# Rotary partners exchanged in PSUM by a 0/1 matmul, in place of a second projection

## The chip, the cores and the metric

The kernel runs on the 8 cores of one Trainium2 chip, each with 2 of the 16 batch rows. A time is that of the slowest core, in device microseconds, and the figure for a kernel is the median over its runs. Engines: TensorE (PE), VectorE (DVE), ScalarE (ACT), GpSimd (POOL), and SyncE (SP), which issues the loads.

## The reference

Six blocks, each followed by a layer norm over `x + block(x)`: differential attention, a long convolution, a mixture of 8 experts, a 16-head attention with quantised weights, a WKV recurrence, and a linear layer with routed low-rank experts. The change touches the first one and, for one engine's order, the second:

```python
q = (x @ Wq).reshape(B, T, H, 2 * DH)      # D=256, T=128, H=16, KV=4, DH=16
k = (x @ Wk).reshape(B, T, KV, 2 * DH)
v = (x @ Wv)
o1 = x1 * c - x2 * s                       # _rope: x1, x2 even and odd columns
o2 = x1 * s + x2 * c
a1 = softmax(q1 @ k1.T * scale + mask); a2 = softmax(q2 @ k2.T * scale + mask)
out = (a1 - lam * a2) @ v
```

The convolution needs all products `k[i] * v[j]` of the channels of a head (context products below).

## The kernel before

Each core loads one wide array `p0_in` in pieces (`P0_PARTS`, `P0_LOADS`, issued by `load`): weight tiles w0 (for K), w1 to w4 (for Q, four heads each), w5 (for V), the two batch rows of x transposed, and the cosine and sine tables. All matrices are float32.

Ten **items** (5 tiles for each of 2 batches) are projected. Item i is tile `i % 5` of batch `i // 5`: items 0 and 5 are K, the others Q. For each, `project` (L347) makes two halves side by side in one PSUM bank, four matmuls of 128x128: the columns themselves, and the same columns in partner order (even and odd exchanged), from weights that were loaded twice in the two orders. `rotate` on VectorE multiplies the first half by the cosine in place (L299) and the second by the signed sine into `rot` (L300), and `add` sums the two into K or Q (L306). Items alternate between banks 6 and 7.

Eight **units** follow (one head in each of 4 groups, times two softmaxes, for a batch): unit k reads Q item `5 * (k // 4) + k % 4 + 1` and the masked keys `kz`, which `mask_keys` on ScalarE makes from K by two copies (L312), for the second batch behind unit 2's exponentials. TensorE writes the causal mask (`pe_causal`, L507, which waits for unit k-2's exponentials) and adds the scores (`pe_scores`, L523); VectorE finds the maxima (`dve_max`, L442); ScalarE makes the exponentials (L435), POOL scales them (L415), VectorE takes the difference (L495), TensorE turns it (L534) inside unit k+4's scores.

The order on each engine is written by hand: a table `items` says behind which unit an item is projected and rotated. TensorE begins with matmuls on a tile of ones (`keep_clock`, L2003), which compute nothing that is used. The context products (`pool_pairs_upper` L750, `pool_pairs_lower` L756) stand on POOL between its scalings, the first four ahead of them.

Of the kernel before, what the change touches and what calls it, by code (L numbers as in the profile page):

```python
# [15 lines left out]
P = 128  # L16
# [16 lines left out]
P0_PARTS = [("w0", 4 * P), ("x0", 2 * T), ("w1", 4 * P), ("tables", 2 * T + 2), ("w2", 4 * P), ("w3", 4 * P), ("w4", 4 * P),  # L33
# [3 lines left out]
P0_LOADS = [(0, P0_AT["w1"]), (P0_AT["tables"], P0_AT["w2"]), (P0_AT["w1"], P0_AT["tables"]),  # L37
            (P0_AT["w2"], P0_AT["w3"]), (P0_AT["w3"], P0_AT["x1"]), (P0_AT["x1"], P0_SIZE)]
TABLES_LANDED = 1
W_LANDED = [0, 2, 3, 4, 4, 5]  # L40
X1_LANDED = 5
# [180 lines left out]
def projections0(nc, m, env, inp):  # L222
# [9 lines left out]
    EARLY = 3  # L232
# [9 lines left out]
    w = [part(f"w{n}", DT * 2 * P).rearrange("p (k c) -> p k c", k=DT) for n in range(NW)]  # L242
    w.append(part(f"w{NW}", DT * P).rearrange("p (k c) -> p k c", k=DT))
# [7 lines left out]
    proj_ps = [bank[6], bank[7]]  # L251
    v_ps = bank[7]
# [7 lines left out]
    roped = m.sem("p0_roped")  # L260
    added = m.sem("p0_added")
# [53 lines left out]
    def dve_first(dve):  # L315
        for i in range(EARLY):
            rotate(dve, i)
            add(dve, i)

# [4 lines left out]
    def pool_const(pool):  # L324
        causal, ident_b = env["causal"], env["ident_b"]
# [5 lines left out]
        pool.wait_ge(const, 4)  # L331
# [5 lines left out]
    def project(pe, i):  # L337
# [4 lines left out]
        if i >= 2:  # L342
            pe.wait_ge(added, i - 1)
        for half in range(2):
            c = slice(half * P, (half + 1) * P)
            for dt in range(DT):
                last = nc.tensor.matmul(proj_ps[i % 2][:, half * T:(half + 1) * T], w[n][:, dt, c], xT[b][:, dt, :],  # L347
                                        start=(dt == 0), stop=(dt == DT - 1))
        last.then_inc(projected, 1)

    def project_values(pe):
        pe.wait_ge(landed[W_LANDED[NW]], 16)
        pe.wait_ge(added, ITEMS)
        for b in range(B):
            for dt in range(DT):
# [5 lines left out]
    items = {0: [3], 1: [4], 2: [5, 6], 3: [7], 4: [8], 5: [9]}  # L361
# [3 lines left out]
                pool_const=pool_const, project=project, project_values=project_values, items=items, early=EARLY,  # L365
# [3 lines left out]
def heads0(nc, m, env, p0):  # L369
# [131 lines left out]
    def pe_causal(pe, k):  # L501
        if k == 0:
            pe.wait_ge(env["const"], 6)
# [1428 lines left out]
def program(nc, inp, out):  # L1932

    with ExitStack() as whole:
# [27 lines left out]
        with ExitStack() as layer0:  # L1962
# [45 lines left out]
        def _(sp):  # L2008
# [7 lines left out]
            pr["load"](sp, 5)  # L2016
# [27 lines left out]
        def _(pool):  # L2044
# [100 lines left out]
        def _(dve):  # L2145
# [3 lines left out]
            for k in range(h0["units"]):  # L2149
                if k == 7:  # L2150
                    h0["dve_turn"](dve, 3)
                h0["dve_max"](dve, k)
                for i in pr["items"].get(k, []):
                    pr["rotate"](dve, i)
                    pr["add"](dve, i)
# [66 lines left out]
        def _(pe):  # L2222
# [5 lines left out]
            keep_clock(12)  # L2228
            pr["project"](pe, 0)
            h0["pe_causal"](pe, 0)  # L2230
            pr["project"](pe, 1)
            h0["pe_causal"](pe, 1)
            pr["project"](pe, 2)
            for k in range(h0["units"]):
                if k >= 2:
                    h0["pe_causal"](pe, k)
                h0["pe_scores"](pe, k)
# [165 lines left out]
```

## Time and profile before

| | |
|---|---|
| median of 3 runs | 196.38 us (196.03 to 196.67) |
| the profiled execution | 196.6 us, with a span of 194.8 us on core 0 |
| spans of the 8 cores | 193.4 to 194.8 us |
| busy on core 0 | PE 182.8, DVE 152.7, ACT 112.6, POOL 110.3 us |
| moved by DMA | 29.87 MB |

The span runs from a core's first instruction to its last; the execution's time is longer than the slowest span by what lies around it. Busy time counts work, not waiting, and a matmul in float32 shows as two records. An engine that is less busy than another can still be the one waited for in one stretch.

### The profile page before, as it was taken

To read this page: it belongs to the slowest core of one execution; us is meant where nothing else is said; L and a number is where in the kernel's file an instruction comes from. 1 tells how busy PE (TensorE), PEld (TensorE's weight loads), DVE (VectorE), ACT (ScalarE), POOL (GpSimd) and SP (SyncE) were. 2 spreads that over 40 slices of the span, in tenths; PEclk is the share of its full clock that TensorE was granted. 3 is DMA by queue.
4 is the path that set the end of the run, shared out by engine and by line. 5 is a ranking of instruction groups with operands and counts; after the bars stand their busy time and mean duration, and the time that the engine had idled before them with its cause. 6 is when DMAs were issued, how large, how long until landed. Compare 5 with 4: busy or idle time off the path is not lost.

```text
span 194.8 us, 4136 instructions; the slowest of 8 cores (193.4 to 194.8 us)
## 1 busy us (share of the span) xinstructions
PE 182.8 (94%) x1344; PEld 162.5 (83%) x1346; DVE 152.7 (78%) x399; ACT 112.6 (58%) x390; POOL 110.3 (57%) x123
## 2 busy tenths in 40 slices
PE   7998999999988999999998899999999999999990
PEld 7866565679976999999978789999999999887780
DVE  0367989947597387998677899999999967688864
ACT  2249988965594443344605868876888666327020
POOL 3065688932146899559413576677667772125222
PEclk9999999999999999999999999999999999999998
DMA  5981899998000799999104879899800000000001
GB/s 144 228 253 24 183 255 311 343 325 295 11 2 5 149 297 367 297 276 282 66 0 165 229 212 188 297 318 214 300 30 3 2 2 3 0 0 0 3 0 54
DMA packets 18133, 29.87 MB, mean 153 GB/s; under 512 B 2720, under 2 KB 7104, under 8 KB 18112
## 3 DMA queue, kind: packets, MB, share of 16 engines
q1 hardware_dynamic: 18112, 29.60, 52.3%
q8 instruction: 11, 0.18, 0.4%
q14 instruction: 10, 0.08, 0.1%
HBM read 29.31 MB, written 0.29 MB: 152 GB/s over the span
## 4 chain that ended last, share of the span: by engine, by line
PE 78%; DVE 10%; DMA 3%; issue 2%; ACT 2%; POOL 2%; SPq 1%; POOLq 0%; DVEq 0%
PE scores L104 22%; PE bank L1473 6%; PE scores L93 6%; PE scores L523 5%; PE bank L1062 5%; PE bank L347 3%; DMA p_in<-in_p_in 3%; PE bank L1463 3%; PE scores L1444 3%; PE scores L771 3%; PE bank L804 2%; PE scores L682 2%; PE scores L1062 2%; DVE ln_stats L145 2%; PE bank L534 2%
## 5 line engine op out<-in xcount | busy, mean ns | idle before, releaser
L1238 POOL TENSOR_TENSOR a_w_lo<-a_w_full,a_w_hi 128x512 fp32r<-128x512 f32 x16 | 21.2, 1324 | 6.9 <-ACT a_w_hi L1228 6.9
L435 ACT ACTIVATE a_probs<-scores,a_negmax 128x128 f32<-128x128 f32 x64 | 22.5, 383 | 2.7 <-DVE a_negmax L442 2.7
L909 POOL TENSOR_TENSOR m_w_lo<-m_w_raw,m_w_hi 128x1024 fp32r<-128x1024 f32 x8 | 19.1, 2387 | 5.3 <-ACT m_w_hi L901 5.2
L202 POOL TENSOR_TENSOR ln_rstd<-ln_var_eps,minus_half 128x1 f32<-128x1 f32 x12 | 6.6, 550 | 26.7 <-DVE ln_var_eps L153 26.7
L1310 POOL TENSOR_TENSOR a_normed<-a_probs,a_recip 128x256 f32<-128x256 f32 x16 | 11.4, 710 | 16.9 <-DVE a_recip L1371 16.9
L415 POOL TENSOR_TENSOR a_scaled<-a_probs,a_factor 128x1024 f32<-128x1024 f32 (+1 forms) x8 | 16.6, 2074 | 6.8 <-DVE a_factor L487 6.7
L1331 ACT ACTIVATE a_probs<-scores,a_negmax 128x128 f32<-128x128 f32 x32 | 11.5, 363 | 13.7 <-DVE a_negmax L1360 13.7
L950 ACT ACTIVATE m_act_g<-scores 128x256 f32<-128x256 f32 x16 | 6.1, 383 | 18.1 <-PE scores L104 14.7
L1246 POOL TENSOR_TENSOR a_wv_lo<-a_wv_full,a_wv_hi 128x256 fp32r<-128x256 f32 x16 | 14.4, 902 | 0.0
L435 ACT ACTIVATION_READ_ACCUMULATOR a_probs<-scores,a_negmax 128x1 f32 x64 | 14.3, 223 | 0.0
L104 PE MATMUL scores<-XTh,a_w_hi 128*128 128x256 f32 x64 | 14.0, 300 | 0.0
L104 PE MATMUL scores<-XTh,m_w_hi 128*128 128x256 f32 x64 | 13.7, 296 | 0.0
L104 PE MATMUL scores<-XTh,a_w_lo 128*128 128x256 f32 x64 | 12.7, 281 | 0.0
L104 PE MATMUL scores<-XTl,a_w_hi 128*128 128x256 f32 x64 | 12.7, 280 | 0.0
L104 PE MATMUL scores<-XTl,m_w_hi 128*128 128x256 f32 x64 | 12.6, 278 | 0.0
L104 PE MATMUL scores<-XTh,m_w_lo 128*128 128x256 f32 x64 | 12.6, 278 | 0.0
L1270 DVE TENSOR_TENSOR a_o_lo<-a_o_full,a_o_hi 128x256 fp32r<-128x256 f32 x16 | 12.5, 780 | 0.0
L2003 PE MATMUL scores<-ones 128*128 128x128 f32 x72 | 11.4, 321 | 1.1 <-DVE sign L2147 1.1
L442 DVE TENSOR_REDUCE a_negmax<-scores 128x8 f32<-128x1024 f32 x8 | 9.8, 1224 | 3.3 <-PE scores L523 3.0
L1062 PE MATMUL bank<-m_w_down,m_hid 128*128 128x256 f32 x48 | 11.8, 382 | 0.2 <-DVE m_acc L1016 0.2
L347 PEld LDWEIGHTS bank<-p_in 128*128 128x128 f32 x80 | 9.7, 191 | 2.7 <-issue 2.0
L2003 PEld LDWEIGHTS scores<-ones 128*128 128x128 f32 x72 | 10.8, 236 | 1.1 <-DVE sign L2147 1.1
(266 smaller groups left out, 602.2 us busy)
## 6 DMA issues: line engine op xcount, KB each, us to landing
a_w_raw<-in_a_w SPq DMA_DIRECT2D x10, 512.0 KB, 6.9
m_w_raw<-in_m_w SPq DMA_DIRECT2D x8, 512.0 KB, 15.6
a_w_more<-in_a_w SPq DMA_DIRECT2D x6, 512.0 KB, 6.9
a_o_raw<-in_a_wo SPq DMA_DIRECT2D x10, 256.0 KB, 6.2
c_toep<-c_rows_dram SPq DMA_DIRECT2D x1, 2048.0 KB, 13.4
m_w_down<-in_m_down SPq DMA_DIRECT2D x8, 256.0 KB, 14.8
a_wv_raw<-in_a_wv SPq DMA_DIRECT2D x4, 512.0 KB, 7.7
a_wv_more<-in_a_wv SPq DMA_DIRECT2D x4, 512.0 KB, 8.5
```

Source lines behind the costliest of these rows:

```text
L93: last = nc.tensor.matmul(out, lhs[i](n), rhs[k](n), start=(i == k == n == 0), stop=(i == 1 and n == tiles - 1))
L104: last = nc.tensor.matmul(out, weights[i](n), x[k](n), start=(i == k == n == 0), stop=(k == 1 and n == tiles - 1))
L347: last = nc.tensor.matmul(proj_ps[i % 2][:, half * T:(half + 1) * T], w[n][:, dt, c], xT[b][:, dt, :], start=(dt == 0), stop=(dt == DT - 1))
L415: nc.gpsimd.tensor_tensor(scaled[:, u % 2, 0:n, :], probs[:, u % 3, 0:n, :], factor[:, u % 2, 0:n].unsqueeze(2).broadcast_to([P, n, T]), A ...
L435: nc.scalar.activation(probs[:, k % 3, r, :], s_all[k % 2][:, r * T:(r + 1) * T], ACT.Exp, bias=negmax[:, k % 2, r:r + 1], accum_out=sums[ ...
L909: nc.gpsimd.tensor_tensor(w_lo[:, e % RING, :, :], w_raw[:, e, :, :], w_hi[:, e % RING, :, :].bitcast(F32), ALU.subtract).then_inc(wlo_don ...
L1062: last = nc.tensor.matmul(out_ps[e % 2][b][:, 0:D], hid[:, e % HRING, ht, tokens(b)], w_down[:, e, ht, :], start=(ht == 0), stop=(ht == HT ...
L1238: nc.gpsimd.tensor_tensor(w_lo[:, h % RING, :, :], w_full[:, h % 2, :, :], w_hi[:, h % RING, :, :].bitcast(F32), ALU.subtract).then_inc(wl ...
L1246: nc.gpsimd.tensor_tensor(wv_lo[:, c % 2, dt, :], wv_full[:, dt, :], wv_hi[:, c % 2, dt, :].bitcast(F32), ALU.subtract).then_inc(wvlo_done, 1)
L1270: nc.vector.tensor_tensor(o_lo[:, h % RING, :], o_full[:, h % 2, :], o_hi[:, h % RING, :].bitcast(F32), ALU.subtract).then_inc(olo_done, 1)
L1473: last = nc.tensor.matmul(out_ps[b][:, 0:D], hd[:, k % RING, tokens(b)], o[:, k % RING, :], start=(k == 0 and at == 0), stop=(k == N - 1 a ...
L2003: nc.tensor.matmul(banks[bank][:, 0:P], env["ones"][:, :], env["ones"][:, :], start=True, stop=True)
```

## The change

The second half of the projection is gone, with the weights in partner order. The loads shrink to 2 x 128 columns a tile and are five, not six; the tables come with w1. VectorE now multiplies the projected item by the sine first (into `rot`) and by the cosine in place. Then TensorE adds `swap.T @ rot` onto it, where `swap` is a 128x128 matrix of zeros and ones that exchanges neighbours (`swap_partners`, new), and VectorE copies the sum out of PSUM into K or Q (`add`). `swap` is made on POOL, by a fill and a selection. Items 4 and 5 go to banks 4 and 5, and items are projected earlier; a second table, `landed_items`, says behind which unit an item is exchanged and copied. There are 10 fill matmuls at the start, not 12. On POOL the products of the second context half for batch 0 move ahead of the first scaling, and those for batch 1 change places.

```diff
-P0_PARTS = [("w0", 4 * P), ("x0", 2 * T), ("w1", 4 * P), ("tables", 2 * T + 2), ("w2", 4 * P), ("w3", 4 * P), ("w4", 4 * P),
+P0_PARTS = [("w0", 2 * P), ("x0", 2 * T), ("tables", 2 * T + 2), ("w1", 2 * P), ("w2", 2 * P), ("w3", 2 * P), ("w4", 2 * P),
             ("x1", 2 * T), ("w5", 2 * P)]
+P0_LOADS = [(0, P0_AT["tables"]), (P0_AT["tables"], P0_AT["w2"]), (P0_AT["w2"], P0_AT["w3"]),
+            (P0_AT["w3"], P0_AT["x1"]), (P0_AT["x1"], P0_SIZE)]
+W_LANDED = [0, 1, 2, 3, 3, 4]
...
-    proj_ps = [bank[6], bank[7]]
+    PLACES = [6, 7, 6, 7, 4, 5, 6, 7, 6, 7]
+    proj_ps = [bank[n] for n in PLACES]
+    def read_by(i):
+        return max((j + 1 for j in range(i) if PLACES[j] == PLACES[i]), default=0)
...
-        nc.vector.tensor_tensor(ps[:, 0:T], ps[:, 0:T], trig[:, 0, :], ALU.mult).then_inc(roped, 1)
-        nc.vector.tensor_tensor(rot[:, i % 2, :], ps[:, T:2 * T], trig[:, 1, :], ALU.mult).then_inc(roped, 1)
+        nc.vector.tensor_tensor(rot[:, i % 2, :], ps[:, 0:T], trig[:, 1, :], ALU.mult).then_inc(roped, 1)
+        nc.vector.tensor_tensor(ps[:, 0:T], ps[:, 0:T], trig[:, 0, :], ALU.mult).then_inc(roped, 1)
...
-        dve.wait_ge(roped, 2 * i + 2)
+        dve.wait_ge(swapped, i + 1)
-        nc.vector.tensor_tensor(out, proj_ps[i % 2][:, 0:T], rot[:, i % 2, :], ALU.add).then_inc(added, 1)
+        nc.vector.tensor_copy(out, proj_ps[i][:, 0:T]).then_inc(added, 1)
...
     def dve_first(dve):
-        for i in range(EARLY):
+        for i in range(2):
             rotate(dve, i)
+        for i in range(2):
             add(dve, i)
+        rotate(dve, 2)
...
+        if read_by(i) > 0:
+            pe.wait_ge(added, read_by(i))
+        if PLACES[i] == 5:
+            pe.wait_ge(lam, 4)
+        for dt in range(DT):
+            last = nc.tensor.matmul(proj_ps[i][:, 0:T], w[n][:, dt, :], xT[b][:, dt, :],
+                                    start=(dt == 0), stop=(dt == DT - 1))
+    def swap_partners(pe, i):
+        if i == 0:
+            pe.wait_ge(env["const"], 6)
+        pe.wait_ge(roped, 2 * i + 2)
+        nc.tensor.matmul(proj_ps[i][:, 0:T], env["swap"][:, :], rot[:, i % 2, :], start=False, stop=True,
+                         skip_group_check=True).then_inc(swapped, 1)
...
-    items = {0: [3], 1: [4], 2: [5, 6], 3: [7], 4: [8], 5: [9]}
+    items = {0: [3, 4], 1: [5, 6], 2: [7], 3: [8], 4: [9]}
+    landed_items = {0: [2], **{k + 1: items[k] for k in items}}
...
             cv["pool_rows"](pool)
+            cv["pool_pairs_upper"](pool, 1, 0)
+            cv["pool_pairs_lower"](pool, 1, 0)
...
-                if k in (1, 3):
-                    cv["pool_pairs_upper"](pool, 1, k // 2)
-                if k in (2, 4):
-                    cv["pool_pairs_lower"](pool, 1, k // 2 - 1)
+                if k == 2:
+                    cv["pool_pairs_lower"](pool, 1, 1)
+                if k == 3:
+                    cv["pool_pairs_upper"](pool, 1, 1)
...
-            keep_clock(12)
+            keep_clock(10)
```

TensorE before, from the first projection (item 0 in bank6) to the scores of unit 0:

```order
L347 MATMUL bank6<-p0_in 128x128 [waits p0_landed0]
L347 MATMUL bank6<-p0_in 128x128 x3
L507 MATMUL scores0<-causal,ident_b 128x512 [waits const]
L507 MATMUL scores0<-causal,ident_b 128x512
L347 MATMUL bank7<-p0_in 128x128 [waits p0_landed2]
L347 MATMUL bank7<-p0_in 128x128 x3
L507 MATMUL scores1<-causal,ident_b 128x512 x2
L347 MATMUL bank6<-p0_in 128x128 [waits p0_added,p0_landed3]
L347 MATMUL bank6<-p0_in 128x128 x3
L523 MATMUL scores0<-p0_kz,p0_Q 128x256 [waits p0_added,p0_kz_done]
L523 MATMUL scores0<-p0_kz,p0_Q 128x256
L523 MATMUL scores0<-p0_kz,p0_Q 128x256 [waits a0_scored] x2
```

TensorE after, from the first projection to the scores of unit 1:

```order
L357 MATMUL bank6<-p0_in 128x128 [waits p0_landed0]
L357 MATMUL bank6<-p0_in 128x128
L526 MATMUL scores0<-causal,ident_b 128x512 [waits const]
L526 MATMUL scores0<-causal,ident_b 128x512
L365 MATMUL bank6<-p0_rot,swap 128x128 [waits p0_roped,const]
L357 MATMUL bank7<-p0_in 128x128 [waits p0_landed1]
L357 MATMUL bank7<-p0_in 128x128
L526 MATMUL scores1<-causal,ident_b 128x512 x2
L365 MATMUL bank7<-p0_rot,swap 128x128 [waits p0_roped]
L357 MATMUL bank6<-p0_in 128x128 [waits p0_added,p0_landed2]
L357 MATMUL bank6<-p0_in 128x128
```

...and behind the scores of unit 0, up to the scores of unit 1:

```order
L365 MATMUL bank6<-p0_rot,swap 128x128 [waits p0_roped]
L293 MATMUL bank5<-p0_lam_prod,ones 128x2 [waits p0_lam]
L357 MATMUL bank7<-p0_in 128x128 [waits p0_added,p0_landed3]
L357 MATMUL bank7<-p0_in 128x128
L357 MATMUL bank4<-p0_in 128x128 [waits p0_landed3]
L357 MATMUL bank4<-p0_in 128x128
L542 MATMUL scores1<-p0_kz,p0_Q 128x256 [waits p0_added,p0_kz_done]
```

Each item has half as many projection matmuls, and a matmul that reads `p0_rot` (the exchange) stands behind them and waits for VectorE; the second projection waits for it in the queue. Item 4 is now projected ahead of unit 1, and unit 1's scores need item 2, whose exchange stands behind unit 0's.

VectorE before, items 0 to 2 and the maxima of unit 0:

```order
L299 TENSOR_TENSOR bank6<-bank6,p0_in 128x128 [waits p0_landed1,p0_projected]
L300 TENSOR_TENSOR p0_rot<-bank6,p0_in 128x128
L306 TENSOR_TENSOR p0_K<-bank6,p0_rot 128x128 [waits p0_roped]
L299 TENSOR_TENSOR bank7<-bank7,p0_in 128x128 [waits p0_projected]
L300 TENSOR_TENSOR p0_rot<-bank7,p0_in 128x128
L306 TENSOR_TENSOR p0_Q<-bank7,p0_rot 128x128 [waits p0_roped]
L299 TENSOR_TENSOR bank6<-bank6,p0_in 128x128 [waits p0_added,p0_projected]
L300 TENSOR_TENSOR p0_rot<-bank6,p0_in 128x128
L306 TENSOR_TENSOR p0_Q<-bank6,p0_rot 128x128 [waits p0_roped]
L442 TENSOR_REDUCE a0_negmax<-scores0 128x8 [waits a0_scored]
```

VectorE after, from item 0 to the copy of item 2:

```order
L303 TENSOR_TENSOR p0_rot<-bank6,p0_in 128x128 [waits p0_landed1,p0_projected]
L304 TENSOR_TENSOR bank6<-bank6,p0_in 128x128
L303 TENSOR_TENSOR p0_rot<-bank7,p0_in 128x128 [waits p0_projected]
L304 TENSOR_TENSOR bank7<-bank7,p0_in 128x128
L310 COPY p0_K<-bank6 128x128 [waits p0_swapped]
L310 COPY p0_Q<-bank7 128x128 [waits p0_swapped]
L303 TENSOR_TENSOR p0_rot<-bank6,p0_in 128x128 [waits p0_added,p0_projected]
L304 TENSOR_TENSOR bank6<-bank6,p0_in 128x128
L461 TENSOR_REDUCE a0_negmax<-scores0 128x8 [waits a0_scored]
L310 COPY p0_Q<-bank6 128x128 [waits p0_swapped]
```

The copy of K stands behind the rotation of item 1, and item 2's copy behind the maxima of unit 0, where its sum stood ahead of them.

## Rows read from the trace of the kernel before

**Rows 1.** Spans of two cores and their granted TensorE clock.

```profile
core 0: 194.8 us, clock 0.997
...
core 7: 194.1 us, clock 0.994
```

**Rows 2.** Timeline of TensorE, core 4: start, duration, line, operands, records.

```profile
6.33 1.38 PE L347 MATMUL bank<-p_in 128*128 128x128 f32 x8
```

**Rows 3.** Timeline of TensorE, core 0, from its first matmul on.

```profile
1.05 5.22 PE L2003 MATMUL scores<-ones 128*128 128x128 f32 x24 [1.05 <-DVE sign L2147]
...
6.11 1.06 PE L347 MATMUL bank<-p_in 128*128 128x128 f32 x8
...
8.33 0.59 PE L507 MATMUL scores<-causal,ident_b 128*128 128x512 bf16 x2
9.02 1.16 PE L347 MATMUL bank<-p_in 128*128 128x128 f32 x8
10.11 0.48 PE L523 MATMUL scores<-p_kz,p_Q 32*128 32x256 f32 x2
```

**Rows 4.** The same of core 7.

```profile
5.26 1.06 PE L347 MATMUL bank<-p_in 128*128 128x128 f32 x8
...
9.95 0.70 PE L523 MATMUL scores<-p_kz,p_Q 32*128 32x256 f32 x4
```

**Rows 5.** Busy time by stretch, core 0: each engine's us, clock, DMA.

```profile
16.00:36.00 20.00, 19.84 (x134) 12.23 (x134) 17.56 (x44) 17.83 (x99) 16.49 (x12) 1.00 0.82 220
```

**Rows 6.** Chain of waits, core 0: start, us, what.

```profile
2.58 6.39 DMA p_in<-in_p_in
...
11.63 1.24 DVE a_negmax L442
...
12.89 2.91 ACT a_probs L435 x16
...
17.65 1.98 PE bank L347 x16
...
20.07 1.42 PE scores L523 x8
21.49 1.09 PE bank L347 x8
...
23.00 0.63 PE scores L523 x4
...
29.74 0.63 PE scores L523 x4
```

**Rows 7.** DMA issues: the third load; size, us to landing.

```profile
p_in<-in_p_in SPq DMA_DIRECT2D x1, 256.0 KB, 4.5
```

**Rows 8.** Timeline, core 0: item 0 on VectorE, its masked keys on ScalarE.

```profile
7.21 0.30 DVE L299 TENSOR_TENSOR bank<-bank,p_in 128x128 f32<-128x128 f32 x1 [6.19 <-PE bank L347]
...
7.41 0.28 DVE L300 TENSOR_TENSOR p_rot<-bank,p_in 128x128 f32<-128x128 f32 x1
...
7.73 0.29 DVE L306 TENSOR_TENSOR p_K<-bank,p_rot 128x128 f32<-128x128 f32 x1
8.05 0.69 ACT L312 ACTIVATE p_kz<-p_K,p_in 128x128 f32<-128x128 f32 x2 [6.04 <-DVE p_K L306]
```

**Rows 9.** VectorE's groups, 24 to 36 us: busy us, mean ns.

```profile
L446 DVE COPY a_diffT<-bank 128x512 f32<-128x512 f32 x4 | 2.6, 651 | 0.0
...
L322 DVE COPY V<-bank 128x256 f32<-128x256 f32 x1 | 0.4, 415 | 0.0
```

**Rows 10.** Timeline of ScalarE, core 0.

```profile
15.64 0.40 ACT L435 ACTIVATE a_probs<-scores,a_negmax 128x128 f32<-128x128 f32 x1
...
21.70 0.73 ACT L312 ACTIVATE p_kz<-p_K,p_in 128x128 f32<-128x128 f32 x2
```

**Rows 11.** Timeline of POOL, core 0.

```profile
9.72 1.04 POOL L750 TENSOR_TENSOR c_pairs<-c_C 128x512 f32<-128x512 f32 x1 [7.10 <-DMA c_C<-in_c_ctx]
...
16.48 1.90 POOL L415 TENSOR_TENSOR a_scaled<-a_probs,a_factor 128x1024 f32<-128x1024 f32 x1 [3.44 <-DVE a_factor L487]
```

More of the change, by code:

```diff
@@ L240, in part @@
         return p0_in[:, at[name]:at[name] + n]
-    w = [part(f"w{n}", DT * 2 * P).rearrange("p (k c) -> p k c", k=DT) for n in range(NW)]
-    w.append(part(f"w{NW}", DT * P).rearrange("p (k c) -> p k c", k=DT))
+    w = [part(f"w{n}", DT * P).rearrange("p (k c) -> p k c", k=DT) for n in range(NW + 1)]
     xT = [part(f"x{b}", DT * T).rearrange("p (k t) -> p k t", k=DT) for b in range(B)]
@@ L260, in projections0 @@
     roped = m.sem("p0_roped")
+    swapped = m.sem("p0_swapped")
     added = m.sem("p0_added")
@@ L330, in pool_const @@
         nc.gpsimd.memset(ident_b[:, :], 0.0).then_inc(const, 1)
-        pool.wait_ge(const, 4)
+        nc.gpsimd.memset(swap[:, :], 0.0).then_inc(const, 1)
+        pool.wait_ge(const, 5)
+        nc.gpsimd.affine_select(out=swap[:, :].rearrange("p (c a) -> p c a", a=2),
+                                in_=swap[:, :].rearrange("p (c a) -> p c a", a=2), compare_op=ALU.not_equal, fill=1.0,
+                                base=-1, pattern=[[-2, P // 2], [1, 2]], channel_multiplier=1).then_inc(const, 1)
         nc.gpsimd.affine_select(out=causal[:, :, :], in_=causal[:, :, :], compare_op=ALU.is_ge, fill=-1e38,
@@ L341, in project @@
             pe.wait_ge(landed[X1_LANDED], 16)
[L342 to L348, printed above, removed]
-        last.then_inc(projected, 1)
+        if read_by(i) > 0:
[5 more added lines that the diff above has]
+                                    start=(dt == 0), stop=(dt == DT - 1))
+        last.then_inc(projected, 1)
+    def swap_partners(pe, i):
[4 more added lines that the diff above has]
+                         skip_group_check=True).then_inc(swapped, 1)
     def project_values(pe):
         pe.wait_ge(landed[W_LANDED[NW]], 16)
-        pe.wait_ge(added, ITEMS)
+        pe.wait_ge(added, ITEMS - 1)
         for b in range(B):
@@ L502, in pe_causal @@
         if k == 0:
-            pe.wait_ge(env["const"], 6)
+            pe.wait_ge(env["const"], 8)
         for h in range(2):
@@ L2152, in _ @@
                 h0["dve_max"](dve, k)
+                for i in pr["landed_items"].get(k, []):
+                    pr["add"](dve, i)
                 for i in pr["items"].get(k, []):
                     pr["rotate"](dve, i)
-                    pr["add"](dve, i)
                 if k == 6:
@@ L2237, in _ @@
                 h0["pe_scores"](pe, k)
+                for i in pr["landed_items"].get(k, []):
+                    pr["swap_partners"](pe, i)
                 if k == 0:
@@ L2312, in rope_rows @@
 def rope_rows(w, kv, rep):
-    import numpy as np
     c = w.reshape(D, kv, rep, 2, DH0)
-    partner = c[..., np.arange(DH0) ^ 1]
-    tiles = []
-    for j in range(rep):
-        tiles += [c[:, :, j].reshape(D, P), partner[:, :, j].reshape(D, P)]
-    return tiles
+    return [c[:, :, j].reshape(D, P) for j in range(rep)]
 def head_rows(w):
@@ L2341 @@
     d = np.arange(P) % DH0
-    sign = np.where(d % 2 == 0, -1.0, 1.0).astype(np.float32)
+    sign = np.where(d % 2 == 0, 1.0, -1.0).astype(np.float32)
     rows = np.arange(P) // (2 * DH0)
@@ L2347, in own_rows @@
         return m.reshape(DT, P, -1).swapaxes(0, 1).reshape(P, -1)
-    w0 = [np.concatenate(tiles, axis=1) for tiles in [wk] + [wq[2 * j:2 * j + 2] for j in range(REP0)]] + [a["L0_attn_Wv"]]
+    w0 = wk + wq + [a["L0_attn_Wv"]]
     p0_parts = {f"w{n}": own_rows(w) for n, w in enumerate(w0)}
```

19 lines of the change are left out of this document (9 added, 10 removed).

## The prediction

> **What bounds the kernel now.** I read the spans of the cores first. Core 0 is the slowest, and a core's span follows the moment at which its first score matmul starts: 10.11 and 9.95 us on cores 0 and 7, with spans of 194.8 and 194.1 [rows 1, 3, 4]. What lies behind that moment takes 184.7 and 184.1 us. So a microsecond won ahead of the first scores should come out at the end. Next, the stretches: between 16 and 36 us, the attention rounds, TensorE is busy 19.84 of 20 us and VectorE 17.56, ScalarE 17.83 [rows 5]. TensorE is the bound there, with two engines close behind. Last, the chain of waits. It starts with the load that brings the weights of item 2 (issued 2.58, there 6.39 later), goes through the scores of unit 0, one reduction and eight exponentials (2.91 us), and from 17.65 on it is TensorE without a pause [rows 6]. TensorE itself was busy nearly up to that load: it waited 0.1 us on core 0 (the masks of 8.33 last 0.59, the projection starts at 9.02 [rows 3]).
>
> **The start, term by term (core 0).** Twelve fill matmuls run from 1.05 until 6.11, at 0.42 us each: two records a matmul, 24 records in 5.06 us [rows 3]. A projection's eight records take 1.06 [rows 3]. So the fills run at the lower of TensorE's two levels (1.2 GHz) and the projection at the higher. The granted clock reads 1.00 in this stretch, so the level is seen from the durations. On core 4 the first projection still took 1.38, on core 7 it began at 5.26 [rows 2, 4]: the rise comes at another moment on every core, and late on the slow ones.
> With ten fills the first projection starts at 1.05 + 10 x 0.42 = 5.3. Its load shrinks from 384 to 256 KB and is the first issued; the third load, behind 769 KB, took 4.5 us to land [rows 7], so a first of 256 KB is there by 5.3. Two matmuls at the low rate cost 0.85, and 0.15 until their end is seen: 6.3.
> Then a hand-off that is new: VectorE multiplies twice. The second op starts 0.20 after the first and lasts 0.30 [rows 8]: 0.5, to 6.8. TensorE exchanges the partners by one matmul. No row has one alone. Lower bound 0.27, a quarter of the 1.09 that four cost in a stream [rows 6]; upper bound 0.50, two records of 0.25 end to end, which nothing in the rows needs. I take 0.40: 1.16 for eight records that start cold after a wait, less six steps of 0.126 ((1.16 - 0.28) / 7) [rows 3]. That gives 7.2.
> Item 1: projection 0.6 (half of 1.16), 7.8; two multiplications, 8.3. Only now does VectorE copy K out of PSUM, as the copy stands behind the second rotation. For the copy, 256 columns take 0.415 and 512 take 0.651 [rows 9], which carries on to 0.30 for 128. K is there at 8.5, against 8.02 before [rows 8], and ScalarE makes the masked keys in 0.69 [rows 8]: 9.2. On TensorE: exchange 8.35 to 8.75, projection of item 2 (whose weights now come third, 641 KB deep, so about as late as the third load before, not the fourth, which came at 8.97) until 9.3. Scores of unit 0 at 9.3, not 10.11: **-0.8 us** (bounds -0.3 with exchanges of 0.5 and slow hand-offs; -1.2 with a clock that has risen early). Core 4, a late riser [rows 2], loses some 0.15 of it. The 0/1 matrix costs POOL a fill and a selection of 128x128; a full product of 128x512 takes it 1.04 [rows 11], so both together take less, and nobody needs the matrix before 6.8 or the masks' constant before 6, with POOL otherwise idle until 9.72.
> The Trainium skill ("VectorE: DVE Perf Modes", the errata section) puts a PSUM-to-SBUF op at 120 cycles plus a cycle per element at 0.96 GHz, an estimate of 0.26 us for the copy; with it the start would be 0.04 shorter than with the row.
>
> **The rounds.** Per item TensorE loses four matmuls in a stream (1.09) and gains two (0.55 to 0.6) and one (0.27 to 0.4): 0.1 to 0.27 less, and never more. In the old clock, with scores of unit 0 where they were:
> Unit 1 gets later. Item 2 is copied out only after the reduction of unit 0 (11.63 + 1.24 + 0.30, less 0.1, since an op starts that much before the one ahead of it ends [rows 6, 8]: 13.1). Eight records of scores take 1.42 and the maxima 1.24 [rows 6], so the exponentials of unit 1 start at about 15.85, not 15.64 [rows 10]. That delay is covered: scores of unit 2 wait for the exponentials of unit 0 (15.80) and reach their end at 17.65 as before. What is queued behind the copy on VectorE is two rotations, then the reduction of unit 1; all end before 16.
> Unit 3: before, two full projections (1.98) lay between 17.65 and its mask [rows 6]. Now two exchanges and one short projection, 1.2. The exponentials of unit 1 end at 18.8, the mask takes 0.42 (from 21.49 + 1.09 to 23.00 [rows 6]), so scores start at 19.3 and not 20.07: -0.8.
> Unit 4: its scores wait for the second batch's masked keys, which ScalarE makes behind the exponentials of unit 2, 21.70 to 22.43 [rows 10]. Nothing there moved. So 22.5, not 23.00: -0.5. Here ScalarE becomes the bound: exponentials of unit 3 start at 22.45, before even the scores of unit 4.
> Unit 6: a round takes 3.37 (two from 23.00 to 29.74 [rows 6]), of which projection and mask are 1.52, so unit 4's scores with the turn in them take 1.85. Its reduction ends at 22.5 + 1.85 + 1.25 = 25.6, exponentials 25.65 to 28.5, the mask behind them, scores at 28.8 and not 29.74: -0.9. Unit 7's reduction follows at -0.9.
> VectorE: an item's three ops take 0.81 from first to last [rows 8]; without the wait of the sum for the product ahead of it they take 0.2 + 0.2 + 0.3, so it gains 0.1 a round. POOL's moved products (1.04 for an upper half, some 0.6 for a lower of half the size) go into its wait before 16.48, which the page gives as 3.44 us [rows 11]; without that cover they would cost 1.6 (also [rows 11]). Its first scaling comes 0.9 later, but the difference made from it is needed only in unit 4.
> Sum for the rounds **-0.85** (bounds -0.3: only the streamed matmuls count and the hand-offs eat the rest; -1.3: 0.27 for five items). Behind unit 7 no instruction changes, and I let the shift pass.
> The profiled execution takes 196.6 for a span of 194.8, 0.2 above the median of 196.38. -0.8 - 0.85 = -1.65 makes 194.95 of the first and **194.7** of the median.
>
> **Rivals.**
> A, both terms hold: 194.7, own range 194.1 to 195.4. Chance 0.53.
> B, one term is eaten. For it: every item now crosses from VectorE to TensorE and back, and VectorE is 88% busy in the rounds [rows 5]; with 0.15 more per crossing the rounds gain nothing. Or the start gives only its two fills on the cores that matter. Against: from unit 3 on an item has a whole round of slack. -0.8: 195.6. Chance 0.18.
> C, the change does not move the end: the attention output and the convolution behind it have hand-offs of their own, and the shift is lost in them or in the next loads. The spans of two cores follow their first scores to within 0.6, which speaks against it: 196.3. Chance 0.12.
> D, more than I count: without the early wait for weights (core 7 starts its first projection at 5.26, 0.85 ahead of core 0, but its scores only 0.16 ahead [rows 3, 4]) and with the clock up early, the start gives 1.2 and the rounds 1.3: 193.9. Chance 0.11.
> E, slower: TensorE's clock rises late. Between 5.3 and 9.3 it now pauses twice for VectorE, by my sum 0.1 and 0.15 us, and its exchanges are single matmuls with a start of their own, where before it had no pause until 8.92 [rows 3]. If it stays at 1.2 GHz until the scores of unit 0 are done, some 3.3 us of matmuls cost 55 to 100% more (0.42 against 0.27 a matmul [rows 3, 6]), +1.8 to +3.3, less the 1.65: 197.2. It decides from about 1.7 us of lost time. Against: core 4 rose at about 6.5, and until 6.8 the new order has hardly a pause. Another way to the same side, reductions late by 0.3 in each of eight rounds, would need 2.4 us that VectorE's own sum doesn't show. Chance 0.06.
> The rule behind E is in the Trainium skill ("TensorE: Matmul & The Clock Gate", the clock gate's part): the low level is the default, and sustained activity releases it. By it, fewer fills and more pauses are a risk; the late rise on core 4 bears out that it does not come at once.
>
> **Numbers.** A measurement of this kernel tells about 0.3% (0.6 us) from no change. A, B and D are faster, less a part of B: 0.78. C and that part are the same: 0.16. E is slower: 0.06. The range from 193.8 to 196.1 takes in A, B and D.
>
> **What would show it.** First scores on core 0 near 9.3 and within 0.3 of each other on cores 0 and 4; no wait for the loads ahead of them; exchanges of 0.3 to 0.4; unit 1's scores waiting for item 2's copy, by 0.1 or less; unit 4's for the masked keys; in the rounds a chain that runs through ScalarE, not TensorE alone; the tail behind the first scores 0.85 shorter. It is wrong if first scores come after 9.8, if the second projection takes over 0.8 (clock), or if reductions wait for copies round after round.

## The result

| | before | after |
|---|---|---|
| median | 196.58 us (20 runs) | 196.01 us (20 runs) |
| ratio | | 0.9969 (0.9961 to 0.9976) |
| the profiled execution | 196.6 us | 195.98 us |
| spans of the 8 cores | 193.4 to 194.8 us | 192.6 to 194.2 us |

The kernel became faster by 0.3%, some 0.6 us: inside the range, and a third of the 1.65 us of the sum. (Executions in which one half of the chip ran at a lower clock, or which took over 1.5% longer than the fastest of the same kernel, are left out of the ratios, here and below, but for kernel 4.)

Spans of cores 0 and 7 after, against [rows 1]:

```profile
core 0: 193.9 us, clock 0.999
...
core 7: 194.2 us, clock 0.991
```

The slowest core is now core 7. TensorE on core 0 after, against [rows 3], from behind the fills; start, duration, line, operands, records, and what idle time stood before them:

```profile
5.48 0.77 PE L357 MATMUL bank<-p_in 128*128 128x128 f32 x4
6.09 0.59 PE L526 MATMUL scores<-causal,ident_b 128*128 128x512 bf16 x2
6.94 0.46 PE L365 MATMUL bank<-p_rot,swap 128*128 128x128 f32 x2 [0.25 <-DVE bank L304]
7.23 0.61 PE L357 MATMUL bank<-p_in 128*128 128x128 f32 x4
7.68 0.59 PE L526 MATMUL scores<-causal,ident_b 128*128 128x512 bf16 x2
8.43 0.49 PE L365 MATMUL bank<-p_rot,swap 128*128 128x128 f32 x2 [0.16 <-DVE bank L304]
8.76 0.64 PE L357 MATMUL bank<-p_in 128*128 128x128 f32 x4
9.39 0.48 PE L542 MATMUL scores<-p_kz,p_Q 32*128 32x256 f32 x2
```

VectorE there, against [rows 8]: the two multiplications of item 0, the copy of K, and further on the copy of item 2.

```profile
6.29 0.29 DVE L303 TENSOR_TENSOR p_rot<-bank,p_in 128x128 f32<-128x128 f32 x1 [5.28 <-PE bank L357]
6.50 0.29 DVE L304 TENSOR_TENSOR bank<-bank,p_in 128x128 f32<-128x128 f32 x1
...
8.29 0.28 DVE L310 COPY p_K<-bank 128x128 f32<-128x128 f32 x1
...
12.03 0.28 DVE L310 COPY p_Q<-bank 128x128 f32<-128x128 f32 x1
```

The wait for the weights of item 2 is gone, and two short waits for VectorE stand in front of the exchanges. First scores come at 9.39, not 10.11. Then the rounds (16 to 36 us, core 0), against [rows 5]:

```profile
16.00:36.00 20.00, 18.93 (x119) 10.53 (x119) 17.64 (x45) 18.31 (x100) 15.37 (x11) 1.00 0.91 269
```

TensorE has 0.91 us less to do there and waits now, ScalarE is busy 0.48 longer. The chain of waits of core 0 after, against [rows 6], shows where:

```profile
10.85 0.42 PE bank L365 x2
11.27 0.31 PE bank L293 x2
11.58 1.09 PE bank L357 x8
12.67 0.68 PE scores L542 x4
...
13.35 0.74 PE scores L542 x4
14.09 0.64 PE bank L365 x4
14.73 0.89 PE bank L357 x8
15.62 0.43 PE scores L526 x2
16.05 0.68 PE scores L542 x4
...
16.74 0.75 PE scores L542 x4
...
17.51 1.24 DVE a_negmax L461
...
18.77 1.22 ACT a_probs L454 x7
...
20.07 1.62 ACT a_probs L454 x9
21.69 0.59 ACT p_kz L316 x2
...
22.32 0.70 PE scores L542 x4
...
24.31 1.24 DVE a_negmax L461
...
25.57 0.86 ACT a_probs L454 x5
...
26.53 1.97 ACT a_probs L454 x11
...
28.54 0.39 PE scores L526
```

From the first scores on to unit 2 it is TensorE alone, with exchanges and projections of four later items between the units. Behind the maxima of unit 2 it crosses to ScalarE: exponentials of unit 2, masked keys, and only then the scores of unit 4. The last rows are the maxima and exponentials of unit 4 and the mask of unit 6.

The best measure of the rounds is how long after the maxima of unit 0 those of a later unit start; that leaves the start out, and the 8 cores agree in it within 0.05 us (unit 1 before: 0.2). Read from VectorE's timeline, core 0, in us; the last three kernels come below:

| maxima of unit | 1 | 2 | 3 | 4 | 5 | 6 | 7 |
|---|---|---|---|---|---|---|---|
| before | 2.51 | 6.06 | 9.89 | 13.30 | 16.67 | 20.04 | 23.45 |
| after | 3.23 | 6.62 | 9.56 | 13.42 | 16.56 | 19.96 | 23.38 |
| item 6 projected twice | 3.23 | 7.06 | 10.00 | 13.84 | 16.99 | 20.37 | 23.79 |
| item 7 projected twice | 3.23 | 6.62 | 10.01 | 13.40 | 16.55 | 19.92 | 23.34 |
| later items, other banks | 3.06 | 6.23 | 9.61 | 13.17 | 16.32 | 19.71 | 23.12 |

The rounds as a whole gave 0.07 us. The first scores, 9.12 to 10.29 over the cores before (mean 9.77), are at 8.48 to 9.67 (mean 9.17): 0.62 on the last core, 0.60 in the mean. Nearly the whole result is the start.

### The profile page after: what moved, and what is told of

The parts are those of the page before. It is cut to its first block, busy times and chain, and to the rows that moved or that the text cites. A ratio compares the mean times of both kernels' runs of the same rounds, so it can differ in the third digit from the quotient of the medians.

```text
span 194.2 us, 4092 instructions; the slowest of 8 cores (192.6 to 194.2 us)
## 1 busy us (share of the span) xinstructions
PE 181.2 (93%) x1322; PEld 159.8 (82%) x1322; DVE 152.1 (78%) x399; ACT 112.1 (58%) x390; POOL 111.1 (57%) x125
## 4 chain that ended last, share of the span: by engine, by line
PE 79%; DVE 11%; ACT 4%; issue 2%; POOL 2%; POOLq 0%; DVEq 0%
PE scores L104 22%; PE scores L93 6%; PE bank L1492 6%; PE bank L1081 5%; PE scores L542 4%; PE bank L1482 3%; PE scores L1463 3%; ACT a_probs L454 3%; PE scores L2023 3%; PE scores L790 3%; PE bank L357 2%; PE bank L823 2%; PE scores L701 2%; PE scores L1081 2%; DVE ln_stats L145 2%
## 5 line engine op out<-in xcount | busy, mean ns | idle before, releaser
L1232 DVE TENSOR_TENSOR a_w_full<-a_w_raw 128x512 f32<-128x512 f32 x10 | 12.0, 1200 | 0.0
L2023 PE MATMUL scores<-ones 128*128 128x128 f32 x68 | 10.8, 320 | 1.1 <-DVE sign L2168 1.1
L542 PE MATMUL scores<-p_kz,p_Q 32*128 32x256 f32 x64 | 11.4, 426 | 0.4 <-ACT p_kz L316 0.2
```

The lines of the kernel that those rows point to most:

```text
L542: nc.tensor.matmul(banks[h][:, i * 2 * T:(i + 1) * 2 * T], Q[c, b, j, :], kz[c, b, :, :].rearrange("p r s -> p (r s)"), start=False, stop= ...
L1232: nc.vector.tensor_tensor(w_full[:, h % 2, :, :], w_raw[h % RAW][:, :, 0, :], w_raw[h % RAW][:, :, 1, :], ALU.mult)\
L2023: nc.tensor.matmul(banks[bank][:, 0:P], env["ones"][:, :], env["ones"][:, :], start=True, stop=True)
```

## The experiments

Fourteen kernels; a ratio is to the kernel before, run beside them on the same chip. Edits are to the changed kernel unless said otherwise.

**1. The changed kernel again.** No edit.

> The changed kernel once more, as the base for the other runs of this call: ratio 0.997 to the kernel before. Scores of unit 0 start 0.6 to 0.7 us earlier on the cores where the clock rises late; from there to the maxima of unit 7 the distance is the same as before to 0.1 us (23.45 before, 23.38 after on core 0, from maxima 0 to maxima 7).

Measured: 0.9976 (0.9958 to 0.9993), on a chip where the kernel before took 198.83. The gain is there on another chip too.

**2. Item 6 projected twice, 3. item 7 projected twice.**

```diff
-        for dt in range(DT):
-            last = nc.tensor.matmul(...)
+        for _ in range(2 if i == 6 else 1):      # the other kernel: i == 7
+            for dt in range(DT):
+                last = nc.tensor.matmul(...)
```

> The two matmuls of item 6's projection are done twice (0.55 us more on TensorE, ahead of the scores of unit 2; same result). Theory 1: the maxima of unit 2 and all that follows come 0.5 us later, ratio 0.9995. Theory 2: the rounds are bound by hand-offs or by ScalarE, TensorE has room: 0.1 us at most, 0.997.

> The same for item 7, whose projection stands between the scores of units 2 and 3. Theory 1: the maxima of unit 3 come 0.5 us later, but unit 4 waits for the masked keys that ScalarE makes behind the exponentials of unit 2, so from the maxima of unit 4 on nothing is lost: 0.997. A third theory (TensorE bounds every round, as before the change): 0.5 us later to the end, 0.9995, like the run with item 6.

Measured: item 6 twice 0.9995 (0.998 to 1.001), item 7 twice 0.9976 (0.9963 to 0.999). The table above has what matters. Four records more of item 6, which stands ahead of the scores of unit 2, moved unit 2 and every unit behind it by 0.4 us, and the end as well: 0.9995 against 0.9976 is 0.4 us, though the two intervals overlap, and from the first scores to the end of the span the cores take 186.55 in the mean, against 186.11 with item 7 twice. In the chain of that kernel (core 0), where the changed kernel has eight records in 0.89:

```profile
15.03 1.34 PE bank L358 x12
```

The same work one unit later moved unit 3 by 0.45 and unit 4 not at all. So units 2 and 3 are bound by TensorE's own work, unit 4 by what hangs on unit 2, and behind unit 3 there is slack: nothing that follows waits for it.

**4. Later items.** The same work, dealt out later:

```diff
-    items = {0: [3, 4], 1: [5, 6], 2: [7], 3: [8], 4: [9]}
+    items = {0: [3], 1: [4, 5], 2: [6, 7], 3: [8], 4: [9]}
```

> Item 4 is projected one unit later (not ahead of the scores of unit 1), item 6 likewise (not ahead of the scores of unit 2), item 7 with it. Theory 1 (the gain of the rounds was given back because projections were moved ahead of the scores of units 1 and 2, where TensorE is what the maxima wait for): the maxima of unit 2 come 0.33 us sooner after those of unit 0, and as the masked keys of the second batch hang on the exponentials of unit 2, the whole rest comes 0.3 us sooner, ratio 0.9953 to before. Theory 2 (the hand-offs between VectorE and TensorE eat the gain in every round): nothing or a loss, as the number of hand-offs is the same and item 6 is handed over later, 0.997 or above.

Measured: 1.0804 (1.0764 to 1.0843), 8% slower; the profiled execution took 210.1 us, the other six 211.7 to 215.5. On four cores (0, 3, 4 and 5) it did up to unit 2 what was expected (3.07, 6.23), then not.
```profile
21.71 0.83 PE L357 MATMUL bank<-p_in 128*128 128x128 f32 x4 [0.97 <-DVE p_Q L310]
```

```profile
20.00:22.00 2.00, 1.03 (x8) 0.84 (x7) 1.70 (x4) 2.00 (x11) 2.00 (x2) 1.00 0.87 213
22.00:24.00 2.00, 2.00 (x10) 0.94 (x8) 1.37 (x5) 2.00 (x13) 0.94 (x2) 0.53 0.84 212
24.00:40.00 16.00, 15.78 (x57) 8.84 (x54) 7.72 (x18) 7.30 (x41) 7.68 (x6) 0.50 0.99 334
40.00:50.00 10.00, 10.00 (x41) 6.11 (x41) 5.49 (x16) 5.82 (x30) 5.59 (x3) 0.53 0.37 130
50.00:60.00 10.00, 9.97 (x71) 8.36 (x70) 6.25 (x39) 5.53 (x19) 2.26 (x3) 1.00 0.00 0
```

Item 8 shares bank 6 with item 6, which now lands too late; TensorE waits 0.97 us for the copy. Right behind that wait the granted clock falls to the lower level (1.2 GHz) and stays there for about 27 us (0.50, and 0.53 in the mean of 40 to 50). The edit had made a bank conflict that was overlooked; the price is the clock's, not the wait's.

The bank is not the whole of it. All eight cores wait 0.96 or 0.97 us for it, and the clock falls behind the wait on five (0, 3, 4, 5 and 7; core 4 is back within 7 us) and not on 1, 2 and 6. Those three and core 7 had lost it already between 12 and 14 us (0.61 to 0.92 in that stretch), with no wait over 0.25 us ahead, so that their unit 2 came at 7.83 to 9.68.

**5. Later items, other banks.** The same table, and `PLACES = [6, 7, 6, 4, 6, 7, 4, 5, 6, 7]`, so that no projection waits for a bank.

> The items of the changed kernel dealt later among the units, as in the run with later items ({0: 3, 1: 4 and 5, 2: 6 and 7, 3: 8, 4: 9}), but with item 7 in bank 4's place and items 8 and 9 in banks long free, so that no projection waits for a copy. If it was the one wait of about 1 us for item 6's bank, and the clock that fell behind it, that made the run before 8% slower: no clock below full after 20 us, maxima of unit 2 still 0.4 earlier against those of unit 0 than in the changed kernel (9.2 for 9.6), and 0.2 to 0.4 left of it from unit 4 on; ratio to the kernel before 0.995 to 0.996. If it was the lesser work of TensorE in the first units that let the clock fall, it falls here as well and the ratio is above 1.03.

Measured: 1.0175 (1.0151 to 1.0199). In the profiled execution, the fastest of its seven (199.54 us), the first theory holds on seven cores of eight, whose spans are 192.7 to 193.2; in each of the others four to seven cores are over 195. Their maxima (last line of the table) are 0.39 earlier at unit 2 than in the changed kernel and 0.25 from unit 4 on. On core 5 (span 197.7) the clock fell all the same:

```profile
10.00:12.00 2.00, 1.98 (x14) 1.38 (x12) 1.07 (x1) 0.31 (x2) 2.00 (x4) 1.00 0.98 308
12.00:14.00 2.00, 1.76 (x9) 0.90 (x9) 0.80 (x4) 1.97 (x12) 1.96 (x4) 0.68 0.25 45
14.00:20.00 6.00, 5.95 (x24) 3.52 (x22) 2.69 (x8) 4.10 (x24) 1.83 (x1) 0.50 0.68 144
```

Both theories were half right: the rounds are set as the first says, and the clock can fall without a long wait ahead of it (the longest on this core is 0.25 us). One core decides the time of eight.

**6. Later items, and the first three in turn.**

```diff
+    PLACES = [6, 7, 4, 6, 7, 4, 6, 5, 7, 6]
...
+    items = {0: [3], 1: [4, 5], 2: [6, 7], 3: [8], 4: [9]}
+    landed_items = {k + 1: items[k] for k in items}
...
     VectorE: rotate 0, add 0, rotate 1, rotate 2, add 1, add 2
     TensorE: project 0, masks, exchange 0, project 1, project 2, exchange 1, exchange 2
```

> The same later items with the first three items rotated and added in turn (VectorE's order: multiply 0, add 0, multiply 1, multiply 2, add 1, add 2), unit 1's causal matmul put where TensorE waits for item 0's multiplications, and the exchanges of items 1 and 2 behind the projections of both. If TensorE's own work ahead of the scores of unit 2 is what held the rounds: scores of unit 0 some 0.1 earlier than in the changed kernel, the maxima of unit 2 6.0 to 6.1 behind those of unit 0 (6.6 in the changed kernel), and from unit 4 on 0.4 to 0.6 less than there; ratio 0.993 to 0.995. If ScalarE's chain of masked keys and exponentials sets the rounds by itself, the maxima of unit 4 on are where the changed kernel has them (13.4, 16.6) and the ratio stays at 0.997.

Measured: 0.9967 (0.9956 to 0.9978). On six cores maxima of unit 2 come at 6.06, as before the change, unit 4's at 13.01 and unit 7's at 22.95: the arrangement takes 0.4 us off the rounds. Unit 2 now waits on these six cores for the exponentials of unit 0, by 0.66 to 0.88 us, as it did before the change (0.66); core 4:

```profile
15.02 0.39 PE L527 MATMUL scores<-causal,ident_b 128*128 128x512 bf16 x1 [0.66 <-ACT a_probs L455]
```

From there to the scores of unit 4 its chain is TensorE's alone, and behind the maxima of unit 4 it goes through ScalarE. But on cores 0 and 1 the clock fell here too, for some 3 us (core 0):

```profile
12.00:14.00 2.00, 1.95 (x10) 1.34 (x9) 1.35 (x4) 1.92 (x11) 1.74 (x4) 0.62 0.34 69
14.00:16.00 2.00, 1.78 (x8) 1.38 (x8) 1.49 (x7) 2.00 (x13) 0.00 (x0) 0.52 0.00 0
16.00:18.00 2.00, 1.95 (x13) 1.10 (x13) 0.65 (x4) 1.78 (x11) 1.59 (x1) 1.00 0.68 172
```

which cost them 0.75 us (unit 4 at 13.77), more than the 0.4. Core 4, with the same busy time up to 12 us (1.98 of 2.00 from 10 to 12), kept it. The time is no better than that of the changed kernel.

**7. The old loads.** Sizes and order as before (w tiles of 4 x 128 columns, tables third), only half of each tile used.

> The changed kernel with the first loads of the size and in the order that they had before (the weights' part for the exchanged columns is loaded and not used). If the smaller loads gave part of the start: first projection and scores of unit 0 0.2 to 0.4 later on all cores, the distances of the later units' maxima from those of unit 0 unchanged within 0.1, ratio 0.998 to 0.999. If the fills ahead of the first projection set the start by themselves, nothing moves: 0.997.

Measured: 1.0163 (1.0121 to 1.0206); neither theory had it. Five cores are as the second expects: first scores 8.59 to 9.69, as with the smaller loads (8.48 to 9.67), and distances unchanged. On the other three (0, 3 and 5) TensorE waits 0.59, 0.60 and 0.71 us for the third load, and there the clock falls behind the wait. It falls 2.2 to 3.1 us after the end of the wait, with TensorE busy again. Core 3 (span 199.0), TensorE and then its stretches:

```profile
8.86 0.71 PE L357 MATMUL bank<-p_in 128*128 128x128 f32 x4 [0.60 <-DMA p_in<-in_p_in]
```

```profile
10.00:12.00 2.00, 1.95 (x11) 1.27 (x9) 1.08 (x2) 0.03 (x1) 2.00 (x3) 0.82 0.84 224
12.00:20.00 8.00, 7.95 (x30) 5.50 (x30) 4.23 (x15) 5.74 (x32) 2.43 (x5) 0.50 0.52 135
```

**8, 9, 10. The fills: 12, 8 and 6 for 10.** `keep_clock(10)` becomes `keep_clock(12)`, `(8)`, `(6)`.

> The changed kernel with the 12 fills of the kernel before instead of its 10. If the fills set the first projection: it starts 0.3 to 0.4 later and so do all later maxima, ratio 0.999. If the first load sets it, as on the cores whose load lands late, it moves less than 0.1 on those cores and the ratio stays at 0.997.

> The changed kernel with 8 fills for 10. If the fills only delay the first projection: it begins up to 0.5 earlier where its load has landed, ratio 0.995 to 0.997. If they are what keeps the clock up through the thin stretch up to 10 us: single cores fall to half the clock between 9 and 16 us, as with the old loads, and the ratio is above 1.01.

> The changed kernel with 6 fills for its 10. With 8 the first projection began at 4.63 at the latest and no core fell below full clock. If fills only delay the projection: the first projection begins up to 0.8 earlier, ratio 0.990 to 0.992. If the first load is reached now (256 KB, 3 to 4.5 us): 0 to 0.4 earlier than with 8 fills and uneven between cores, ratio 0.992 to 0.994. If the clock needs the fills: first projections of 1.4 us and over, or single cores at half clock behind 9 us, ratio 0.997 and above.

**11. The kernel before with 10 fills.** `keep_clock(12)` becomes `keep_clock(10)` in the kernel before.

> The kernel before with 10 fills for its 12, and nothing else. If fewer fills alone gave the start of the changed kernel: first projection and scores of unit 0 some 0.5 earlier, ratio 0.997, as the changed kernel with 12 fills measured 0.999. If the loads of the kernel before (its third load lands near 9.0) hold the first scores anyway: the projection begins earlier but the scores of unit 0 move by less than 0.2 on most cores, ratio 0.999 to 1.000, with a longer wait of TensorE for the third load. If that longer wait lets the clock fall, as it did on three cores of the changed kernel with the old loads: ratio above 1.01 with granted clocks of 0.96 to 0.98 on single cores.

Measured, with the first scores from TensorE's timeline of each core:

| | ratio | first scores, mean (latest) of 8 cores |
|---|---|---|
| before, 12 fills | 1 | 9.77 (10.29) |
| before, 10 fills | 1.0000 (0.9982 to 1.0017) | 9.78 (10.21) |
| changed, 12 fills | 0.9991 (0.9981 to 1.0000) | 9.63 (10.23) |
| changed, 10 fills | 0.9969 (0.9961 to 0.9976) | 9.17 (9.67) |
| changed, 8 fills | 0.9934 (0.9921 to 0.9947) | 8.60 (9.14) |
| changed, 6 fills | 0.9958 (0.9941 to 0.9974) | 8.28 (8.92) |

The first scores are those of one execution for each kernel, and the moment at which the clock rises differs from core to core: the first projection of the kernel before starts between 5.26 and 6.34. From that spread a mean is good to 0.1 or 0.2, an estimate; the ratios rest on all executions.

With the fills left at 12 the changed kernel is not told apart from the one before. Each two fills less bring the first scores forward by 0.5 us, until at 6 the first load is met (waits of 0.27 and 0.29 on cores 2 and 4) and the projections themselves run slowly. With 6 the slowest core's span is still shorter than with 8 (193.2 against 193.5), but the execution is longer than its slowest span by 2.5 to 2.8 us, against 1.8 to 1.9 with 8; what takes that time the traces don't show.

In the kernel before, two fewer bring nothing on the mean, and in four executions of six they cost 5 us. Its core 3:

```profile
7.47 0.59 PE L507 MATMUL scores<-causal,ident_b 128*128 128x512 bf16 x2
9.12 1.16 PE L347 MATMUL bank<-p_in 128*128 128x128 f32 x8 [1.05 <-DMA p_in<-in_p_in]
10.21 1.39 PE L523 MATMUL scores<-p_kz,p_Q 32*128 32x256 f32 x6
```

Cores 0 and 3 wait for the third load, and on core 3 the clock fell after it (0.50 from 12 to 24 us, span 200.0). The other six start the projection by 5.5 and do part of it at the lower level (eight records in 1.20 to 1.87, for 1.06 at the higher), so they win little. Four of its six executions took 201.7 to 202.4; the ratio is of the other two. The clock did not fall with 8 or 6 fills in the changed kernel, so fewer fills alone do not make it fall. The slowest core with 8 fills, core 4 until its first scores:

```profile
4.63 1.06 PE L357 MATMUL bank<-p_in 128*128 128x128 f32 x4
5.48 1.06 PE L526 MATMUL scores<-causal,ident_b 128*128 128x512 bf16 x2
6.37 0.77 PE L365 MATMUL bank<-p_rot,swap 128*128 128x128 f32 x2
6.93 0.65 PE L357 MATMUL bank<-p_in 128*128 128x128 f32 x4
...
9.14 1.24 PE L542 MATMUL scores<-p_kz,p_Q 32*128 32x256 f32 x6
```

Real work runs at the lower level until about 6.9 here (four records in 1.06, then in 0.65) and the engine comes to the higher one all the same: here a fill does nothing that the projection would not do.

**12. GpSimd's products at their old places.**

```diff
-            cv["pool_pairs_upper"](pool, 1, 0)
-            cv["pool_pairs_lower"](pool, 1, 0)
...
-                if k == 2:
-                    cv["pool_pairs_lower"](pool, 1, 1)
-                if k == 3:
-                    cv["pool_pairs_upper"](pool, 1, 1)
+                if k in (1, 3):
+                    cv["pool_pairs_upper"](pool, 1, k // 2)
+                if k in (2, 4):
+                    cv["pool_pairs_lower"](pool, 1, k // 2 - 1)
```

> The changed kernel with the convolution's products on GpSimd put back at their old places. If they are hidden, as the forecast has it: nothing moves, ratio 0.997 as for the changed kernel, all distances of maxima within 0.05. If the moved products clear GpSimd for the first scaling: first scaling and every unit behind it later by up to 0.4, ratio 0.998 to 0.999.

Measured: 0.9966 (0.9953 to 0.9979), maxima within 0.03 of the changed kernel's. Hidden, as forecast.

**13. Kernel 6 with 12 fills, 14. kernel 6 with 8.**

> The kernel with later items and the three first items rotated in turn, with 12 fills for 10. There two of eight cores fell to half the clock from 12.7 to 16 us. If it was that its first units' work follows too few fills: no core falls below full clock, first projection 0.5 later, distances of the maxima as on its undisturbed cores (6.06, 13.0, 16.15), ratio 0.997. If the fall has nothing to do with the fills: single cores fall again, ratio 0.999 or more.

> The kernel with later items and the first items rotated in turn, with 8 fills for 10. If the fall of the clock on single cores (2 of 8 with 10 fills, none in the profile with 12) comes with fewer fills: half clock on two cores or more near 12 us, ratio 0.997 and above. If it comes at random with this order of the units: in the profile none to two cores, ratio 0.993 to 0.997. If it comes with neither: first scores 0.9 earlier and unit 4 on 0.4 less behind them than in the changed kernel, ratio 0.991.

Measured: 1.0020 (1.0005 to 1.0036) and 0.9937 (0.9918 to 0.9955). In both profiles no core loses the clock in the rounds, and all 16 have the short distances (unit 2 6.06, unit 7 22.95). But with 12 fills the time is worse than the 0.997 that was expected without a fall of the clock. The profiled execution (196.41) is the best of its six. Four others took 197.1 to 197.2, each with one to three cores at 195.1 to 195.5 and granted clocks of 0.989 or 0.990, which the two fallen cores of kernel 6 have as well (0.989 and 0.990). So the clock probably falls there too, whatever the fills; no trace was kept that shows it. With 8 fills it isn't told apart from the plain kernel with 8 fills, where 0.4 us less was expected: its latest first scores are at 9.43 (core 2) and not 9.14. So the best version is the changed kernel with 8 fills, 0.66% below the one before, or kernel 14, as good within the interval.

## Why the prediction was wrong

**The rounds, -0.85: this term failed**, at the sentence that the delay of unit 1 "is covered" and the scores of unit 2 "reach their end at 17.65 as before". It took the exponentials of unit 0 for what unit 2 waits for and didn't add up TensorE's own work ahead of it, which the order of the changed kernel had laid open: items 3 and 4 are projected and exchanged, and 5 and 6 projected, before unit 2 is scored. Unit 1 has the same fault: its scores don't wait for item 2's copy, which is done at 12.31, but stand in TensorE's queue until 12.67, and its maxima came 0.72 later, where the sum has about 0.4. Row by row of the chain after: 0.42 + 0.31 + 1.09 + 1.42 + 0.64 + 0.89 + 0.43 + 1.43 (the last scores) = 6.63 from the end of unit 0's scores, where the sum had 6.02 (11.63 to 17.65, [rows 6]). The table has it: 6.06 before, 6.62 after. Item 6 twice shows that it is this queue: work put into it comes out whole. The later items take 0.39 of it away, and in kernel 6, where the queue is shorter still, unit 2 is back at 6.06 and waits for the exponentials of unit 0, as the sum had assumed.

**Unit 3, -0.8, came as -0.33, and unit 4, -0.5, as +0.12**: both less the 0.56 of unit 2, so the gains counted behind it (0.89 and 0.44) were right in size. Unit 4's was bound by masked keys on ScalarE as forecast (item 7 twice moves it by nothing), but "nothing there moved" was false: these stand behind the exponentials of unit 2. **Units 6 and 7, -0.9,** came as -0.08 and -0.07, which less the 0.56 of unit 2 is -0.64 and -0.63; the remaining 0.26 was lost between units 4 and 6. From the scores of unit 4 to those of unit 6 the sum had 6.3 us, the chain after has 6.61 (22.32 to 28.93): 1.99 for scores and turn (1.85 in the sum), 2.93 for the exponentials (2.85), 0.43 up to the scores behind the mask (0.3, though the same sum takes 0.42 at unit 3). Even kernel 6, without the queue of unit 2, has only -0.5 at unit 7, so a part of the -0.9 was never there.

**The start, -0.8, measured -0.72 on core 0, -0.62 on the latest core.** Step by step, with the forecast in brackets: the first projection starts at 5.48 (5.3), as a fill costs 0.44 where the clock stays low throughout, as on cores 2 and 4 before; VectorE follows 0.81 later (1.0); two multiplications 0.50 (0.5); from their end to the exchange 0.15 and 0.05 (nothing); exchange 0.42 to 0.49 (0.40, near the upper bound of 0.50); copy 0.28 (0.30); first scores 9.39 (9.3). That the total is so near is in part luck: the clock of core 0 rose within the first projection, which took 0.61 up to the next matmul and not 0.85 (0.86 on core 2), and that made up for the later start. The copy's estimate by the Trainium skill ("VectorE: DVE Perf Modes"), 0.26, is 0.02 below the trace. What the sum hid is which part earns it. Its first projection is 0.81 earlier than before (5.3 for 6.11), so two fills less are the whole of its -0.8, and the exchange brings nothing. The runs agree: of 0.60 in the mean, 0.14 are left with 12 fills. The smaller loads matter since they let the fills go: fewer fills with the old loads cost time on the cores that wait for a load (kernels 7 and 11). "Within 0.3 of each other on cores 0 and 4" was wrong, they are 0.73 apart.

**The tail** took the shift as forecast: 0.60 at the start and 0.07 in the rounds make 0.67, and the time is 0.6 shorter. From the first scores to the end of the span it is 184.3 us in the mean over the cores, before and after, where the forecast had 0.85 less. Rival C is out: the 0.6 us of the start come out at the end, and so do, in size, the 0.4 us that item 6 twice put into the rounds. **GpSimd** was hidden (kernel 12).

**Rival B** is nearest in size: by the ratio the median of 196.38 would become 195.8, and B has 195.6. But its term was eaten by TensorE's queue, not by hand-offs between engines. That the time lies inside the range is owed to the start alone. **Rival E** did not happen here: granted clocks of 0.991 to 0.999. Its two pauses for VectorE were there (0.25 and 0.16 us) and did not do it. In other kernels the clock did fall: behind waits of 0.59 to 1.05 us for a load or a bank (kernels 4, 7 and 11), though not behind each of them, and with no wait over 0.25 us ahead (kernels 4, 5 and 6). So a wait is neither enough nor needed, and its condition stays open. The Trainium skill ("TensorE: Matmul & The Clock Gate", section "HAM oscillation — how this bites in real kernels") describes kernels whose clock falls again while TensorE waits for a DMA. The run with the old loads agrees in part: the three cores that waited 0.59 to 0.71 us for a load lost it, but 2.2 to 3.1 us later, with TensorE busy for 1.95 us or more of the 2.00 around it. Kernels 4 to 6, where it fell without a wait for a DMA, don't have this cause.

## What to carry to other kernels

When work is moved earlier in an engine's queue, add up that engine's own instructions between two milestones, even where the old trace shows it waiting for somebody else there. Measure later milestones from an early one, core by core: it separates start and rounds, and one doubled instruction tells which unit is bound by what. Fills that warm the clock were a cost here as soon as the loads no longer needed the time: try the number again after each change of the loads. Look at each core and at more than one execution: the profiled one was the fastest of its kernel in 4, 5 and 13.

## What the hardware showed that was not expected

The clock falls in the midst of a busy kernel. A wait of 0.97 us of TensorE was followed by some 27 us at 1.2 GHz (kernel 4, core 0); waits of 0.60 and 1.05 for a load by about 14 us at that level on core 3 (kernels 7 and 11), from about 2 us after the wait. It is no rule from the wait alone: core 0 of kernel 11 waited 0.94 for the same load and kept its clock,

```profile
9.10 1.16 PE L347 MATMUL bank<-p_in 128*128 128x128 f32 x8 [0.94 <-DMA p_in<-in_p_in]
```

and so did core 7 of the kernel before (0.79), three cores of kernel 4 (0.96) and six of kernel 6 (0.66 to 0.88, for the exponentials). In kernel 6 two cores lost it that had the same busy time as others that didn't.

One thing sets the cores apart that lost it between 12 and 14 us in kernels 4, 5 and 6: their clock had risen late at the start, so that the first projection began at 5.48 or 5.49 us, behind ten fills at the lower level. Of the nine such cores in the three profiles seven lost it (four of four, one of one, two of four), of the 15 others none. It is a finding of three traces and not tested, and it is not enough: the changed kernel has four such cores (0, 2, 6 and 7), and none lost it. A slower core costs the whole chip's time, so an order that is 0.25 us shorter on seven cores can be the slower one (kernel 5).

A lone exchange, a 128x128 matmul in float32 whose result is waited for, takes 0.42 to 0.49 us, and 0.64 for two in a row. The 12 fills of the kernel before hid its wait for the third load on most cores; 0.44 and 0.79 us of it were left on cores 3 and 7.
